# Layer three's two score products: 128-row contractions per head against 32-row contractions side by side, masks in one product each

**Profile.** The page is one execution under the profiler, slowest core; times in us unless marked ns, Lnnn a source line. Parts: engine busy times, 40 slices in busy tenths (PEclk is TensorE's granted clock), DMA queues, the critical chain, the costliest instruction groups (busy, mean ns, idle before and its releaser), DMA issues. The chain is left out here.

```text
span 863.2 us, 22549 instructions
## 1 busy us (share of the span) xinstructions
PE 670.8 (78%) x8636; PEld 519.8 (60%) x8636; DVE 682.9 (79%) x1807; ACT 526.8 (61%) x937; POOL 250.9 (29%) x324
## 2 busy tenths in 40 slices
PE   0488898699999999979879877999959005588782
PEld 0266787467777777757767656888834005366661
DVE  5888876786798989888895578767587987688977
ACT  2346787699999999927656552665627212166671
POOL 3641285100000020015176552334320400244333
PEclk9999999899999999999999999999979556789995
DMA  6476320100000000033320111332010000223201
GB/s 240 140 242 177 97 77 2 25 2 2 2 2 14 20 20 26 2 109 86 98 58 3 25 44 33 85 87 74 14 25 1 0 0 0 74 53 72 51 9 49
DMA packets 90716, 46.19 MB, mean 54 GB/s; under 512 B 72810, under 2 KB 87571, under 8 KB 90227
## 3 DMA queue, kind: packets, MB, share of 16 engines
q1 hardware_dynamic: 83874, 38.22, 15.9%
q0 software_dynamic: 6736, 6.55, 2.7%
HBM read 30.80 MB, written 16.65 MB: 55 GB/s over the span
## 5 line engine op out<-in xcount | busy, mean ns | idle before, releaser
L1293 ACT ACTIVATE PR<-bank 128x512 f32<-128x512 f32 x256 | 151.5, 594 | 119.9 <-PE bank L814 65.1
L1663 DVE TENSOR_REDUCE NM<-bank 128x4 f32<-128x512 f32 x256 | 172.6, 678 | 23.5 <-PE bank L743 21.7
L743 PE MATMUL bank<-SK,SQ 128*128 128x128 f16 x1024 | 114.5, 227 | 27.7 <-DVE NM L1663 15.8
L812 PE MATMUL bank<-SQ,SK 128*128 128x128 f16 x1024 | 132.2, 221 | 0.5 <-ACT PR L1293 0.5
L143 DVE SCALAR_TENSOR_TENSOR REGION<-REGION,HS 128x512 f16<-128x512 f32 x144 | 104.2, 762 | 28.0 <-ACT REGION L1337 27.3
L1330 ACT ACTIVATE REGION<-bank,EXPERTS 128x512 f32<-128x512 f32 x144 | 108.4, 780 | 6.1 <-PE bank L690 5.3
L743 PEld LDWEIGHTS bank<-SK,SQ 128*128 128x128 f16 x1024 | 82.5, 103 | 48.9 <-DVE NM L1663 17.7
L651 POOL DMA_DIRECT2D SQ<-NMR x128 | 69.6, 545 | 124.0 <-DVE NMR L143 114.4
L688 PE MATMUL bank<-REGION 128*128 128x128 f16 x576 | 99.9, 221 | 4.2 <-DVE REGION L143 3.9
L1337 ACT ACTIVATE REGION<-REGION,EXPERTS 128x512 f16<-128x512 f32 x144 | 100.5, 728 | 0.0
L689 PE MATMUL bank<-REGION 128*128 128x128 f16 x576 | 99.9, 221 | 0.0
(11 more groups left out here) (315 smaller groups left out, 1579.7 us busy)
## 6 DMA issues: line engine op xcount, KB each, us to landing
SK<-kscr SPq DMA_DIRECT2D x64, 128.0 KB, 2.6
SQ<-qscr SPq DMA_DIRECT2D x224, 32.0 KB, 2.3
kscr<-PJH SPq DMA_DIRECT2D x32, 128.0 KB, 2.2
qscr<-PJH SPq DMA_DIRECT2D x32, 128.0 KB, 2.2
REGION<-up_w_in SPq DMA_DIRECT2D x3, 768.0 KB, 5.1
REGION<-down_w_in SPq DMA_DIRECT2D x3, 768.0 KB, 7.1
kscr<-PJL SPq DMA_DIRECT2D x16, 128.0 KB, 2.2
qscr<-PJL SPq DMA_DIRECT2D x16, 128.0 KB, 2.2
```

What stands on the lines that cost most here:

```text
L743: mm = pe.matmul(dst[:, cols], SQ[:, slot, j, cols], SK[:, slot, cols], start=L != 2, stop=True)
L812: mm = pe.matmul(dst[:, cols], SK[:, slot, cols], SQ[:, slot, j, cols], start=L != 2, stop=L in NEAR)
L1293: act.activation(PR[:, m % 4, :], bank[2 + m % 2][:], ACT.Exp, scale=float(DK) ** -0.5).then_inc(exp_done, 1)
L1663: ins = dve.tensor_reduce(to, bank[n % 2][:].rearrange("p (g t) -> p g t", g=NG), AX.X, ALU.max, negate=True)
```

**Old kernel.**

- median of 3 runs: 868.08 us
- lowest to highest: 863.64 to 869.13 us
- the profiled execution: its own time / its span: 865.05 / 863.2 us
- mean granted TensorE clock: 0.924
- PE busy: 670.8 us (78%)
- PEld busy: 519.8 us (60%)
- DVE busy: 682.9 us (79%)
- ACT busy: 526.8 us (61%)
- first and last mask product of the scores, L742: 517.6 us, 614.1 us

**Task.**

```python
def _L2_xattn_ref(q, k, v, mask, Wq, Wk, Wv, Wo):
    H = 16
    B, S, D = q.shape
    dk = D // H
    query = (q @ Wq.T).reshape(B, S, H, dk).transpose(0, 2, 1, 3)
    key_ = (k @ Wk.T).reshape(B, S, H, dk).transpose(0, 2, 1, 3)
    value = (v @ Wv.T).reshape(B, S, H, dk).transpose(0, 2, 1, 3)
    scores = jnp.einsum('bhqd,bhkd->bhqk', query, key_) / jnp.sqrt(jnp.float32(dk))
    scores = jnp.where(mask[:, None, :, :] == 0, jnp.float32(-1000000000.0), scores)
    attn = jax.nn.softmax(scores, axis=-1)
    x = jnp.einsum('bhqk,bhkd->bhqd', attn, value)
    x = x.transpose(0, 2, 1, 3).reshape(B, S, D)
    return x @ Wo.T
```

**Patch.** In layer three, one function forms the scores of unit n + 1 and the shifted scores of unit n - 12 together. Each bank first gets its mask as one product of 512 columns in place of four of 128. Then the eight head products alternate between the two banks, and each contracts only the 32 rows of its own head group: rows 32ju of the one unit and 32jm of the other, which differ because the units are 13 apart. A call ahead of the loop forms the scores of unit 0. The other layers keep their loops.

```diff
+            def scores_ready(L, n):
+                b, j = divmod(n, 4)
+                if j == 0:
+                    pe.wait_ge(stack_in[b % SLOTS], stacked(L, b))
+                    if b in FIRST:
+                        pe.wait_ge(first_in[b // 2], 64 * (L + 1))
+                if n >= 2:
+                    pe.wait_ge(max_done, UNITS * L + n - 1)
             def scores(L, n):
...
-                    if L == 2:
-                        pe.matmul(dst[:, cols], IDB[:], MB[:, b, :], start=True, stop=False)
-                    mm = pe.matmul(dst[:, cols], SQ[:, slot, j, cols], SK[:, slot, cols], start=L != 2, stop=True)
+                    mm = pe.matmul(dst[:, cols], SQ[:, slot, j, cols], SK[:, slot, cols], start=True, stop=True)
...
-                        if L == 2:
-                            pe.matmul(dst[:, cols], MB[:, b, :], IDB[:], start=True, stop=False)
-                        mm = pe.matmul(dst[:, cols], SK[:, slot, cols], SQ[:, slot, j, cols], start=L != 2, stop=L in NEAR)
+                        mm = pe.matmul(dst[:, cols], SK[:, slot, cols], SQ[:, slot, j, cols], start=True, stop=L in NEAR)
...
+                def side_by_side(n):
+                    u, m = n + 1, n - ST_LAG - wait
+                    first, second = u < UNITS, 0 <= m < UNITS
+                    (bu, ju), (bm, jm) = divmod(u, 4), divmod(m, 4)
+                    own, other = bank[u % 2], bank[2 + m % 2]
+                    if first:
+                        scores_ready(L, u)
+                        pe.matmul(own[:], IDB[:], MB[:, bu, :].rearrange("p (o k) -> p o k", o=1).to_broadcast((P, NG, P)),
+                                  start=True, stop=False)
+                    if second:
+                        pe.wait_ge(max_in[jm][bm % 2], 16 * (NB // 2 * NEAR.index(L) + bm // 2 + 1))
+                        if m >= 2:
+                            pe.wait_ge(exp_done, units0 + m - 1)
+                        pe.matmul(other[:], MB[:, bm, :], IDB[:].rearrange("p (o t) -> p o t", o=1).to_broadcast((P, NG, P)),
+                                  start=True, stop=False)
+                    for g in range(NG):
+                        cols = slice(P * g, P * (g + 1))
+                        if first:
+                            rows, slot = slice(32 * ju, 32 * (ju + 1)), bu % SLOTS
+                            mine = pe.matmul(own[:, cols], SQ[rows, slot, ju, cols], SK[rows, slot, cols], start=False, stop=g == NG - 1)
+                            if g == NG - 1:
+                                mine.then_inc(s_done, 1)
+                        if second:
+                            rows, slot = slice(32 * jm, 32 * (jm + 1)), bm % SLOTS
+                            theirs = pe.matmul(other[:, cols], SK[rows, slot, cols], SQ[rows, slot, jm, cols], start=False, stop=g == NG - 1)
+                            if g == NG - 1:
+                                theirs.then_inc(st_done, 1)
+
+                if L == 2:
+                    side_by_side(-1)
                 for n in range(STEPS + wait):
-                    if n < UNITS and not (L == 1 and n < 2):
+                    if L == 2:
+                        side_by_side(n)
+                    elif n < UNITS and not (L == 1 and n < 2):
                         scores(L, n)
...
-                    if 0 <= n - ST_LAG - wait < UNITS:
+                    if 0 <= n - ST_LAG - wait < UNITS and L != 2:
                         shifted(n - ST_LAG - wait)
```

More of the change, by code:

```diff
@@ L724, in queries @@
                          XTH[:, BC * c:BC * (c + 1), :], XTL[:, BC * c:BC * (c + 1), :]).then_inc(p_mm, 1)
+            def scores_ready(L, n):
[6 more added lines that the diff above has]
+                    pe.wait_ge(max_done, UNITS * L + n - 1)
             def scores(L, n):
-                units0, batches0 = earlier(L)
                 b, j = divmod(n, 4)
@@ L731, in scores @@
                 dst = bank[n % 2]
[L732 to L738, removed]
+                scores_ready(L, n)
                 for g in range(NG):
                     cols = slice(P * g, P * (g + 1))
-                    if L == 2:
-                        pe.matmul(dst[:, cols], IDB[:], MB[:, b, :], start=True, stop=False)
-                    mm = pe.matmul(dst[:, cols], SQ[:, slot, j, cols], SK[:, slot, cols], start=L != 2, stop=True)
+                    mm = pe.matmul(dst[:, cols], SQ[:, slot, j, cols], SK[:, slot, cols], start=True, stop=True)
                 mm.then_inc(s_done, 1)
```

**Outcome.** Change in run time: +1.2%.

| | before | after |
|---|---|---|
| median | 867.49 us | 877.25 us |
| lowest to highest | 863.64 to 869.13 us | 875.20 to 879.12 us |
| the profiled execution: time / span | 865.05 / 863.2 us | 879.12 / 877.3 us |
| PE busy / instructions | 670.8 us / 8636 | 678.1 us / 8252 |
| mean granted TensorE clock | 0.924 | 0.915 |

The changed kernel is slower: ratio 1.012, 95% interval 1.0092 to 1.0148, which is 9.8 us between the medians.

What follows compares the result with a forecast made beforehand. The prediction took TensorE to bound layer three's loop. Up to 11 us saved by overlapping head products, against 8 us for added array-shape changes, gave about -3 us: 865 us, range 854 to 877 us.

Steps and rivals of the forecast that it cites:

- TensorE bounds the loop before: In layer three's loop, TensorE was taken as the limit, busy 9.8 to 10.0 of every 10 us.
- The head products that lie in different rows run together: In layer three's two-unit steps, eight head products overlap, taking about 0.22 us instead of 0.45: up to 11 us saved.
- A change of array shape costs 0.1 us: In layer three's steps, about 0.1 us per change; three more changes cost 0.15 us a step, 8 us over 52 steps.
- The net of 3 us gained: Over layer three's 52 two-unit steps, overlap gain less shape changes gives about -3 us, with room on VectorE and ScalarE.
- The slower case that was named: In layer three, small products' weight loads don't overlap, head products keep 0.45 us, shape changes cost 8 us: 876 us.

**Why the prediction was wrong.**

The prediction was 865 us, a gain of 3 us, with a range of 854 to 877 us; 877.25 us was measured, a loss of 9.8 us. The main cause is the order, not the products: with the scores of layer three formed one unit ahead, and nothing else changed, the kernel took 874.90 us against 867.55, which is 7.3 of the 9.8 us. With the scores back in their own step and the same 32-row pairs (the shifted products taking the head groups in another order) it took 870.74 us, 6.5 us less than the changed kernel.

- TensorE bounds the loop before: right for the kernel before, where it was busy 9.8 to 10.0 of every 10 us. In the changed kernel it was busy 8.88 to 9.67, and VectorE no more than 6.51, so no engine bounds it by its own work; they wait for each other.
- The head products that lie in different rows run together: right. The two of a pair start within 0.01 us, and four pairs stand 0.06 us apart, so eight products take about 0.22 us where they took 0.45, as forecast. The Trainium skill, "TensorE: Matmul & The Clock Gate", Part 3, gives about 4 ns between the starts of such products; the trace agrees within its hundredth of a microsecond.
- A change of array shape costs 0.1 us: right. The distance behind the last mask is 0.31 us where 0.21 stands between masks, and 0.15 us behind the last pair where 0.06 stands between pairs; with 128-row products behind the same mask it is 0.22 us. The Trainium skill, "TensorEngine Tiling (Array Packing)", Key Properties, says that a change of tiling mode drains the engine; the trace agrees in that each change costs 0.09 to 0.10 us, and does not show what the engine does in it.
- The net of 3 us gained (11 us from the pairs, 8 us lost to the changes of shape), since VectorE and ScalarE have room for it: this is the step that failed. It put the cost of moving the scores a step at nothing. (Its sums count 52 steps with both units where the changed kernel has 51, which is under 0.3 us.) The net of the products was small, as forecast: with the scores back in their own step and 32 rows only where two units are present, a step takes 1.49 us against 1.525 in the traces, 1.6 us over 52 steps, though the kernel's time of 866.92 us is not to be told from that of before. What was left out is that the scores moved a step and their consumers did not. TensorE then needed the maxima of the unit before, not of the one before that, and these stood in VectorE's order behind a subtraction that waits for TensorE's transposes by way of ScalarE: 1.85 us of idle VectorE each time, 1.10 before. A step with both units went from 1.525 to 1.70 us, and to 1.67 us with the scores moved and nothing else. Room in an engine's busy share says nothing of when its work comes in the order.
- The maxima are one of two such rings. With VectorE's maxima moved ahead as well VectorE's idle time fell to 0.75 us a batch and the kernel still took 876.92 us, because the reload of the stacked operands had lost a step too: 6.8 us of waits for that DMA in the weight loads. With a sixth slot for them besides, those waits were gone and the kernel took 869.73 us, a step 1.48 us. So the reload alone can hold the pace; more slots with the maxima in their old step were not run, so how the loss divides between the two rings stays open.
- The slower case that was named, in which the weight loads of the small products don't overlap, came to 876 us, close to the measured time by luck: its mechanism did not occur, for the pairs ran at 0.06 us.
- A second, smaller cost was missed as well: the blocks with one unit only, 26 in the changed kernel and 24 with the scores in their own step. They have the two changes of shape, and nothing runs beside them: at full clock such a block took 0.63 us with 32 rows and 0.44 us with 128. With the scores in their own step, giving these blocks back their 128 rows took the kernel from 870.74 to 866.92 us. The granted clock differs too. With 32 rows it stood at 0.50 (1.2 GHz) from 521 to 530 us and from 536 to 539 us, with 128 at 1.00 (2.4 GHz) in 521 to 527 and 536 to 539 us. Of the 5.1 us by which that stage is shorter in the trace, 1.4 lie in the blocks behind the pairs, where the clock stood at 1.00 from 612 to 633 us in both, and 2.2 in the paired blocks, which are the same in both, but where the clock stood at 0.50 to 0.64 from 536 to 542 us in the one and at 1.00 in the other; so both the shape and the clock have a part, and the runs don't part the two further.
- What is left of the 9.8 us beside the 7.3 is not settled. With all 128 rows in the changed kernel's order the time was 874.50 us, 2.8 us less, but the intervals overlap. The changed kernel's clock fell to 0.55 in 536 to 539 us, where this one's stayed at 1.00, so the clock is a rival there to the shape of the lone blocks.

**What to carry to other kernels.**

When a producer is moved a step ahead in a software pipeline, list every wait that comes back to it (buffers freed, operands reloaded, results of other engines) and move each by the same step or give it another buffer; one left behind can take back the gain, and mending one alone may show nothing while a second holds the same pace, as it did here with the maxima mended and the reload left (876.92 us). Where the step is moved only to bring two pieces of work into different array rows, another order of the pieces may do the same without touching the pipeline. Small tiles cost time where nothing runs beside them (870.74 against 866.92 us here): keep the full shape where one stands alone. Beside each other they gained 1.6 us in the traces and nothing that is clear in the kernel's time.

**What the runs showed of the hardware.**

- Two products of 32 rows in different row groups, 128 columns each, with their own weights and into different PSUM banks, run at the pace of one: a pair every 0.06 us, as fast as single 128-row products (0.056 us).
- The change between full products and 32-row products cost 0.09 to 0.10 us each way, so a block of two masks and four pairs took 0.85 us with both changes in it, against 0.89 us for the sixteen products in full shape, without a change. Alone, a 512-column mask and four 32-row products took 0.63 us, against 0.44 us with 128 rows.
- The four kernels with such lone 32-row blocks had a mean granted clock of 0.68 to 0.87 over 518 to 545 us, the four with 128 rows in them 0.94 to 1.00, in one trace each. In the lowest, TensorE was busy 2.63 of 3 us with 20 matmuls in the stretch before the clock stood at 0.50; with 128 rows in the same blocks it was busy 1.79 of 3 us with 16, and the clock stayed at 1.00. Why the busier engine lost its clock the runs don't show.
